# A decoder kernel in which the routing norm is finished one stage ahead and work moves between engines

**Profile.** How to read it: one execution, slowest core, us unless ns; L and a number is a source line. 1 busy time by engine, 2 the same in 40 slices (tenths; PEclk the granted TensorE clock), 3 DMA queues, 4 the chain that set the end, 5 groups by cost and what they waited for, 6 DMA issues and landing times. The chain is left out here.

```text
span 2005.8 us, 34014 instructions
## 1 busy us (share of the span) xinstructions
PE 1727.1 (86%) x10987; PEld 1382.7 (69%) x10988; DVE 1266.2 (63%) x2355; ACT 762.6 (38%) x1944; POOL 1046.7 (52%) x994
## 2 busy tenths in 40 slices
PE   5989995776997999999999578876999998688994
PEld 4777773665997999999999444434666665476773
DVE  6555655867224566556665469973677766488775
ACT  2243345732112323332333234433555565434431
POOL 3455574522777999888910376712334321655540
PEclk8999997888998999999999789986999999799997
DMA  7970102012557777777744454402000000200000
GB/s 268 396 279 17 38 22 80 21 51 76 209 209 228 241 237 243 239 222 229 237 137 137 157 160 125 132 19 85 1 2 1 2 2 4 104 6 17 22 16 26
DMA packets 107713, 235.63 MB, mean 117 GB/s; under 512 B 12848, under 2 KB 19568, under 8 KB 107440
## 3 DMA queue, kind: packets, MB, share of 16 engines
q1 hardware_dynamic: 75120, 135.12, 19.6%
q0 software_dynamic: 27360, 89.68, 14.2%
q10 hardware_dynamic: 5088, 8.84, 1.2%
HBM read 133.46 MB, written 100.14 MB: 116 GB/s over the span
## 5 line engine op out<-in xcount | busy, mean ns | idle before, releaser
L1640 PE MATMUL bank<-r_up_hi,r_xt_hi 128*128 x508 | 182.5, 359 | 0.0
L1642 PE MATMUL bank<-r_up_lo,r_xt_hi 128*128 x508 | 171.6, 338 | 0.0
L1641 PE MATMUL bank<-r_up_hi,r_xt_lo 128*128 x508 | 170.9, 336 | 0.0
L2290 ACT ACTIVATE e_prob<-bank,e_neg_top 128x128 f32<-128x128 f32 (+3 forms) x256 | 131.7, 525 | 101.3 <-DVE e_neg_top L2442 95.8
L2442 DVE TENSOR_REDUCE e_neg_top<-bank 128x2 f32<-128x256 f32 (+3 forms) x128 | 104.1, 823 | 66.5 <-PE bank L2353 64.2
L1709 DVE TENSOR_TENSOR r_ht_lo<-bank,r_ht 128x128 fp32r<-128x128 f32 x127 | 37.0, 291 | 165.1 <-ACT r_ht L1597 165.1
L1137 POOL DMA_INDIRECT x_slots<-c_xn,c_slot_i x96 | 93.9, 978 | 80.8 <-DVE c_slot_i L1384 51.9
L1825 POOL DMA_INDIRECT d_picked<-y_slots,c_slot_i x96 | 107.3, 1117 | 27.9 <-issue 27.9
L2363 PE MATMUL bank<-ident,e_prob 128*128 128x128 f32 x640 | 107.8, 290 | 11.1 <-DVEq L2464 4.2
L1597 ACT CAST r_ht<-bank 128x256 fp32r<-128x256 f32 x127 | 47.3, 373 | 181.9 <-PE bank L1650 181.9
L1591 ACT ACTIVATE r_act_g<-bank 128x192 f32<-128x192 f32 x127 | 42.1, 332 | 166.4 <-PE bank L1642 166.4
(11 more groups left out here) (403 smaller groups left out, 5293.9 us busy)
## 6 DMA issues: line engine op xcount, KB each, us to landing
r_rows<-x_slots SPq DMA_DIRECT2D x127, 256.0 KB, 3.3
y_slots<-r_y SPq DMA_DIRECT2D x127, 256.0 KB, 2.8
x_slots<-c_zeros SPq DMA_DIRECT2D x15, 2048.0 KB, 19.0
c_up_raw<-in_wg_all_dram POOLq DMA_DIRECT2D x15, 384.0 KB, 4.1
c_up_raw<-in_wu_all_dram POOLq DMA_DIRECT2D x15, 384.0 KB, 4.7
r_up_raw<-in_wg_all_dram POOLq DMA_DIRECT2D x15, 384.0 KB, 4.5
r_up_raw<-in_wu_all_dram POOLq DMA_DIRECT2D x15, 384.0 KB, 4.8
rounded_context<-a_w_raw ACTq DMA_DIRECT2D x16, 256.0 KB, 2.0
```

What stands on the lines that cost most here:

```text
L1640: nc.tensor.matmul(out, xt_hi[:, u.slot(2), c], hi, start=c == 0, stop=False)
L1641: nc.tensor.matmul(out, xt_lo[:, u.slot(2), c], hi, start=False, stop=False)
L1642: last = nc.tensor.matmul(out, xt_hi[:, u.slot(2), c], up_lo[:, k, c, :].rearrange("p a n -> p (a n)"), start=False, stop=c == EC - 1)
L2290: nc.scalar.activation(prob[:, u % 2, j, 0:cols], bank[j][:, 0:cols], ACT.Exp, bias=neg_top[:, PLACE[t] % 4, h:h + 1], accum_out=total[:, ...
```

**Timings so far.**

| | before |
|---|---|
| median of 3 executions | 2005.15 us (2004.35 to 2009.08) |
| the profiled execution's own time | 2007.54 us |
| its span | 2005.8 us |
| mean granted TensorE clock | 0.926 |
| busy PE / DVE / ACT / POOL | 1727.1 / 1266.2 / 762.6 / 1046.7 us |

**Task.**

```python
x = x + attention(layernorm(x))                       # stage A
x = x + xattn(layernorm(x), ctx)                      # stage B
x = x + ffn(layernorm(x), gate_w, wg, wu, wd, ...)    # stages C, R, D
...                                                   # layer 1: attention, attention, feed-forward

def xattn(x, weight):                 # fp8 e4m3 rounding in blocks of 128
    xq = quant_dequant_act_1x128(x)   # q = fp8(xb * 448 / amax), back times amax / 448
    wq = quant_dequant_weight_128x128(weight)
    return einsum('emk,enk->emn', xq, wq)

def ffn(h, ...):
    scores = sigmoid(h @ gate_w); top 6 of 32 experts for each token
    routed = sum over the 6 of weight * (silu(h wg) * (h wu)) wd
    shared = silu(h @ sg) * (h @ su) @ sd
    return routed + shared
```

**Change tried.** In stage B, ScalarE scales a pair ahead of the four first context copies, dequantises pair 0 one step sooner, and VectorE's splits of the first context banks come after its maxima and powers of that step. The moments, reciprocal deviation and shift for stage C are computed at the end of stage B, in three parts (after tiles 8, 14 and 16). In stage C ScalarE normalises, three tiles ahead, with scale and bias; the gate's copy and remainder come later in the streams of ScalarE and VectorE, and TensorE awaits the gate only at the first gate product. GpSimd, not VectorE, computes the remainders of the shared expert's weights.

```diff
--- before.py
+++ after.py
@@ -93,6 +93,7 @@
         self.neg_half = self.sb("neg_half", [P, NT])
         self.warm = self.sb("warm", [P, 2])
         self.eps = self.sb("eps", [P, 1])
+        self.shift = self.sb("x_shift", [P, NT])
 
     def sb(self, name, shape, dt=F32):
         return self.inner.enter_context(self.nc.sbuf_tensor(name, shape, dt))
@@ -753,10 +754,11 @@
         PAIRS = NT // 2
         RING = 6
         parts = (range(0, 2), range(2, 8), range(8, NT))
+        next_parts = (range(0, 8), range(8, 14), range(14, NT))
         w = sb("b_w", [P, 2, KB, E])
         wt_hi = sb("b_wt_hi", [P, 2, KB, E], F32R)
         wt_lo = sb("b_wt_lo", [P, 2, KB, E], F32R)
-        shift = sb("b_shift", [P, NT])
+        shift = core.shift
         rows = sb("b_rows", [P, RING, 2, E])
         magic = sb("b_magic", [P, 2, 2 * E])
         amax = sb("b_amax", [P, RING, 2 * KB])
@@ -770,6 +772,8 @@
         added, rounded, deq_done = sem("b_added"), sem("b_rounded"), sem("b_deq_done")
         wt_ps, wt_hi_done, wt_done = sem("b_wt_ps"), sem("b_wt_hi_done"), sem("b_wt_done")
         xt_ps, xt_hi_done, xt_done = sem("b_xt_ps"), sem("b_xt_hi_done"), sem("b_xt_done")
+        next_moments, next_shifted, next_rstd = sem("b_next_moments"), sem("b_next_shifted"), sem("b_next_rstd")
+        next_shift = sem("b_next_shift")
         o_ps, x_done, stats_done, dve_step = sem("b_o_ps"), sem("b_x_done"), sem("b_stats_done"), sem("b_dve_step")
 
         def w_bank(n):
@@ -809,6 +813,12 @@
                     pool.wait_ge(added, p + 1)
                     nc.gpsimd.tensor_tensor(pair_rows(p), pair_rows(p), magic[:, p % 2], ALU.subtract).then_inc(rounded, 1)
                 core.clear_used()
+                for n, part in enumerate(next_parts):
+                    cols = slice(part.start, part.stop)
+                    pool.wait_ge(next_moments, part.stop)
+                    nc.gpsimd.tensor_scalar(core.rstd[:, cols], core.moments[:, cols, 1], LN_EPS, None, ALU.add).then_inc(next_shifted, 1)
+                    pool.wait_ge(next_shifted, n + 1)
+                    nc.gpsimd.tensor_tensor(core.rstd[:, cols], core.rstd[:, cols], core.neg_half[:, cols], ALU.pow).then_inc(next_rstd, 1)
 
             @block.scalar
             def _(act):
@@ -852,11 +862,13 @@
                     nc.scalar.copy(xt_hi[:, i % 4], by_chunk(x_bank(i)[:])).then_inc(xt_hi_done, 1)
 
                 for j in range(-5, PAIRS):
+                    if 0 <= j + 3 < PAIRS:
+                        scale(j + 3)
                     if j == -3:
                         for n in range(KB):
                             split_w(n)
-                    if 0 <= j + 3 < PAIRS:
-                        scale(j + 3)
+                    if j == -2:
+                        dequantize(0)
                     if j + 5 < PAIRS:
                         normalize(j + 5)
                     if j == -1:
@@ -867,7 +879,7 @@
                             split_w(i + KB)
                         if 0 <= i < NT - 2:
                             split_x(i + 2)
-                    if 0 <= j + 2 < PAIRS:
+                    if 0 < j + 2 < PAIRS:
                         dequantize(j + 2)
 
             @block.tensor
@@ -960,14 +972,24 @@
                     nc.vector.tensor_tensor(core.x[:, i], core.x[:, i], o_bank(i)[:], ALU.add).then_inc(x_done, 1)
                     dve.wait_ge(x_done, i + 1)
                     nc.vector.bn_stats(core.stats[:, i, :], core.x[:, i]).then_inc(stats_done, 1)
+                    if i + 1 in (8, 14, NT):
+                        finish(next_parts[(8, 14, NT).index(i + 1)])
+
+                def finish(part):
+
+                    for t in part:
+                        dve.wait_ge(stats_done, t + 1)
+                        nc.vector.bn_aggr(core.moments[:, t, :], core.stats[:, t, :]).then_inc(next_moments, 1)
+
+                def finish_shift():
+                    dve.wait_ge(next_rstd, 3)
+                    nc.vector.scalar_tensor_tensor(out=shift[:], in0=core.moments[:, :, 0], scalar=-1.0, in1=core.rstd[:],
+                                                   op0=ALU.mult, op1=ALU.mult).then_inc(next_shift, 1)
 
                 for n in range(3):
                     moments(n)
                 make_shift(0)
                 for j in range(-5, PAIRS):
-                    if j == -3:
-                        for n in range(KB):
-                            split_w(n)
                     if j == -1:
                         split_x(0)
                         split_x(1)
@@ -982,12 +1004,16 @@
                             split_w(i + KB)
                         if 0 <= i < NT - 2:
                             split_x(i + 2)
+                    if j == -3:
+                        for n in range(KB):
+                            split_w(n)
                     if j == -5:
                         make_shift(1)
                     if j == -4:
                         make_shift(2)
                 add(NT - 1)
-                dve.wait_ge(stats_done, NT)
+                finish_shift()
+                dve.wait_ge(next_shift, 1)
     core.end_phase()
 
 
@@ -1043,7 +1069,6 @@
     core.inner = inner
     with inner:
         sb, sem = core.sb, core.sem
-        dve_stats, pool_stats, rstd_ready = core.norm_stats("c")
         bank = core.banks
         GT = 4
         NGRP = NT // GT
@@ -1130,7 +1155,15 @@
             def _(pool):
                 nc.gpsimd.memset(gate_hi[:].bitcast(F32), 0.0).then_inc(gate_zero, 1)
                 nc.gpsimd.memset(gate_lo[:].bitcast(F32), 0.0).then_inc(gate_zero, 1)
-                pool_stats(pool)
+
+                def split(e):
+                    pool.wait_ge(up_hi_done, e + 1)
+                    nc.gpsimd.tensor_tensor(up_lo[:, e], up_raw[:], up_hi[:, e].bitcast(F32), ALU.subtract).then_inc(up_done, 1)
+                    pool.wait_ge(down_hi_done, e + 1)
+                    nc.gpsimd.tensor_tensor(down_lo[:, e], down_raw[:], down_hi[:, e].bitcast(F32), ALU.subtract).then_inc(down_done, 1)
+
+                for e in range(SHARED):
+                    split(e)
                 for t in range(NT):
                     pool.wait_ge(slot_done, t // GT + 1)
                     for k in range(TOPK):
@@ -1142,11 +1175,16 @@
 
             @block.scalar
             def _(act):
-                act.wait_ge(loaded_gate, NLOAD)
-                act.wait_ge(gate_zero, 2)
-                nc.scalar.copy(gate_hi[:, :, 0:NX], gate[:]).then_inc(gate_hi_done, 1)
-                nc.scalar.copy(ones_b[:], ones).then_inc(masks_done, 1)
-                nc.scalar.copy(upper_b[:], upper).then_inc(masks_done, 1)
+                def normalize(t):
+                    nc.scalar.activation(xn[:, t], core.x[:, t], ACT.Identity, scale=core.rstd[:, t:t + 1], bias=core.shift[:, t:t + 1])\
+                        .then_inc(xn_done, 1)
+
+                def tables():
+                    act.wait_ge(loaded_gate, NLOAD)
+                    act.wait_ge(gate_zero, 2)
+                    nc.scalar.copy(gate_hi[:, :, 0:NX], gate[:]).then_inc(gate_hi_done, 1)
+                    nc.scalar.copy(ones_b[:], ones).then_inc(masks_done, 1)
+                    nc.scalar.copy(upper_b[:], upper).then_inc(masks_done, 1)
 
                 def xt(t):
                     act.wait_ge(xt_ps, t + 1)
@@ -1169,8 +1207,14 @@
                     act.wait_ge(down_loaded, 16 * (e + 1))
                     nc.scalar.copy(down_hi[:, e], down_raw[:]).then_inc(down_hi_done, 1)
 
+                for t in range(3):
+                    normalize(t)
                 for t in range(NT):
+                    if t + 3 < NT:
+                        normalize(t + 3)
                     xt(t)
+                    if t == 1:
+                        tables()
                     if t % GT == 1 and t > GT:
                         lanes_of(t // GT - 1)
                     if t % GT == 2 and t > GT:
@@ -1207,8 +1251,6 @@
 
             @block.tensor
             def _(pe):
-                pe.wait_ge(gate_done, 1)
-
                 def x_transpose(t):
                     pe.wait_ge(xn_done, t + 1)
                     if t >= 2:
@@ -1219,6 +1261,8 @@
 
                 def lanes_of(g):
                     pe.wait_ge(xt_done, GT * (g + 1))
+                    if g == 0:
+                        pe.wait_ge(gate_done, 1)
                     if g >= 2:
                         pe.wait_ge(lane_done, g - 1)
                     tok = slice(GT * g, GT * (g + 1))
@@ -1310,27 +1354,12 @@
 
             @block.vector
             def _(dve):
-                dve_stats(dve)
-                dve.wait_ge(gate_hi_done, 1)
-                nc.vector.tensor_tensor(gate_lo[:, :, 0:NX], gate[:], gate_hi[:, :, 0:NX].bitcast(F32), ALU.subtract).then_inc(gate_done, 1)
-                dve.wait_ge(rstd_ready, 1)
-                dve.wait_ge(loaded_gate, NLOAD)
                 steps = Count(dve, dve_step)
-
-                def normalize(t):
```

(18 more changed lines are left out.)

**Forecast.** No engine alone was taken to bound the changed stretches: TensorE waits for a chain through ScalarE, VectorE and GpSimd. Head -1.6, hand-over -2.9 and routing -1.0 sum to -5.5 us, giving 1999.6 us, range 1993.5 to 2004.5.

**Effect.** New time over old: 0.9968, so close to no change.

| | before | after |
|---|---|---|
| median of 15 executions each, taken in turn | 2006.68 us | 2000.37 us |
| lowest to highest | 2004.35 to 2009.08 us | 1992.57 to 2004.82 us |
| ratio, 95% interval | | 0.9968 [0.996, 0.9977] |
| profiled execution: own time, span | 2007.54, 2005.8 us | 2002.64, 2000.9 us |
| its granted clock | 0.926 | 0.925 |

The kernel became 6.3 us faster (0.32%), against 5.5 us forecast from 2005.15 us. Its times scatter more: over 12 us instead of 5.

A forecast was written before the change was run, and what follows sets the result against it.

The forecast's parts named there:

- Head of the cross-attention stage: Cross-attention stage's start: scaling pair 0 first lets GpSimd round it about 5 us sooner; first product 1.6 us sooner.
- new wait at the third context bank: Cross-attention head: VectorE's splits come later, so a wait of about 2.5 us arises, counted within the 1.6 us.
- Hand-over between the stages: Around the barrier before routing: last tiles' statistics add about 1.5 us, first transpose needs one normalisation; net about -2.9 us.
- Routing: Routing's first part: VectorE loses 8.4 us of normalisations and 5.9 us of splits, ScalarE gains 16 normalisations; -1 us.
- GpSimd's splits of the shared expert's weights: Routing: 2.35 us for 1024 columns, about 3.5 us for 1536, finished before they are needed.
- the other side: Routing: VectorE's small operations stretch beside GpSimd's splits, ScalarE's pacing stalls TensorE; costing 7 us, 2007 us; slower 0.05.
- ScalarE as the pacer: Routing: with 16 normalisations of 0.76 us ScalarE paces at about 1.3 us a tile, VectorE 1.2 us plus splits.
- VectorE's relief: Routing: VectorE, at 36.7 of 42 us, loses 8.4 us of normalisations and 5.9 us of splits; gain less, -1 us.
- Carried to the end: Whole kernel: all of the -5.5 us lies ahead of the scatter, which follows the slot computation, so should reach the end.

**Why the prediction was right in sum and wrong at one term.**

The change made the kernel 6.3 us faster (0.9968 [0.996, 0.9977]); 5.5 us had been forecast. The main cause that the traces show is that two waits of TensorE became shorter: the one ahead of the first product of the cross-attention stage by 2.1 us, and the one between that stage's last product and the first transpose of the routing stage by 3.0 us. They account for 5.1 us; how much of the rest, and of the total, is scatter between builds stays open, as told below.

- **Head of the cross-attention stage, forecast -1.6 us.** The prediction had ScalarE scale the first pair ahead of its context copies, so that the first product comes sooner, less a new wait at the third context bank. Right in mechanism. The profile has stage start to first product at 25.0 instead of 27.1 us, and the new wait (2.5 us forecast) measured 2.3. All five profiled kernels with the new order have 25.0 us, all three without it 27.1 or 27.2. With the new order alone, the stretch from first to last product did not grow (71.9 against 72.8 us), so the lead was kept; that kernel was 2.6 us faster (0.9987 [0.9977, 0.9998]), but kernels with no instruction moved came out as much below the kernel before, so this total proves little.
- **Hand-over between the stages, forecast +1.5 us before the barrier, -2.9 us net.** Right. From the last product to the next stage's first instruction it took 3.9 instead of 2.3 us, and from the last product to the first transpose 4.8 instead of 7.8 us; all four profiles of kernels with the new hand-over have 4.8, all four without it 7.8. It was not tried alone. The gain is that a power over 16 columns (2.93 us) and the gate's copy no longer stand ahead of the first normalisation, while two columns' power (0.71 us) does.
- **Routing, from its first transpose to the first slot number, forecast -1.0 us.** This is the step that failed in the profile: 52.9 instead of 50.7 us, +2.2. The prediction added up GpSimd's splits of the shared expert's weights, found them done before they are needed, and left their effect on VectorE out of the sum, though it named VectorE's stretching beside GpSimd as the other side. In the profile the mask of the first expert choice, on VectorE, took 4.30 instead of 0.96 us because it began 0.04 us after GpSimd's 3.53 us weight remainder. With that remainder held until the second choice, and all else left, the mask took 0.96 us, TensorE's wait at that point 0.97 instead of 4.22 us, routing 49.4 us, and the kernel 1996.1 us (0.9955 [0.9942, 0.9968]). The two kernels run alike up to tile 9 and part at tile 10, 3.2 us apart. So without the collision routing is 1.2 us shorter than before, close to the forecast; as three other profiles with the routing code of before had 50.4 to 52.4 us, that closeness may be luck. The Trainium skill, "SBUF — State Buffer", "Who interferes with whom", calls the port pair that VectorE shares with GpSimd an exclusive lock, and says that a VectorE instruction with two SBUF inputs contends with a GpSimd instruction that reads SBUF, as here, and that issue order decides who blocks. The trace agrees: 4.30 us when the mask came second; 0.96 us when it came 0.33 us first, and then GpSimd's remainder took 3.98 instead of 3.53 us.
- **ScalarE as the pacer, 1.3 us a tile.** Right for the first tiles only. A normalisation took 0.81 us, not 0.76, ScalarE had no gap in the first 11 us, and tile 9 was transposed 16.8 us after tile 0 instead of 15.0, in the kernel after and with the remainder held alike. So ScalarE's load, the gate's copies included, costs 1.8 us up to there; this is read from the traces and was not tried alone. From tile 9 to 11 VectorE's relief wins 3.4 us (5.3 instead of 8.7 us) where nothing collides. Beyond, ScalarE is no pacer: over the whole stretch it was busy for 30.7 of 52.9 us and waited up to 3.9 us at a time for TensorE's gate products.
- **Carried to the end.** The prediction let all of the gain reach the end of the kernel, as it lies ahead of the scatter. The profiled executions agree: first slot to the end took 1519.6 us before and 1520.1 after. Over the eight profiles this stretch took 1516.3 to 1523.6 us, so a few microseconds given back there would not be seen.

Whether the collision happens is decided by tenths of a microsecond, and the start of GpSimd's remainder hangs on a weight load by DMA (ScalarE's rounding ahead of it waited 0.40 us for that load). With the same instructions and another address for one small tensor, the mask came first, the stretch took 49.6 us, and nothing was lost. That an unlucky and a lucky order alternate between executions would help to explain why the times spread over 12 us; it was seen in one profile each and not counted, so it is only argued.

What the sum of stretches does not settle: with collision the three terms give -2.1 - 3.0 + 2.2 = -2.9 us, without it -2.1 - 3.0 - 1.2 = -6.3 us. The measured -6.3 fits the second, but that may be luck. The kernel before with only a 64-byte tensor's place changed, no instruction moved, took 2000.7 against 2006.0 us (0.998 [0.9969, 0.999]) at a mean granted clock of 0.9296 against 0.9267; with an unused 64-byte tensor instead it was 0.999 [0.9979, 1.0001]; and the work of the kernel after, at the addresses of before, gave 0.9985 [0.9973, 0.9997], half the gain. One line through the 114 executions whose clock is on record, the traced ones left out, with a level for each kernel, has 1.28 us (standard error 0.11) less for each 0.001 of mean granted clock; at equal clock the kernel after is 3.2 us (standard error 0.6) below before. So about half of the 6.3 us goes with a higher granted clock. Nor is all of the other half safely the change's: on the same line the two kernels with no instruction moved lie 1.2 and 1.8 us (standard errors 0.7 and 0.6) below before, and the work of the kernel after at the addresses of before 2.1 us (0.6). Whether the moved work, the addresses or chance raised the clock stays open: in the trace of the kernel after the clock was also low where TensorE had just waited (0.51 behind the 4.22 us wait), and the two kernels that tested the address alone differ. That the forecast total came true within 1 us is therefore in part luck; what is shown is the 5.1 us of shorter waits and the collision.

Nor were the 2.4 us which the profiled execution gained before the cross-attention stage a gain of the change: the attention stage's code is the same, and it ended between 324.3 and 329.6 us in eight profiles.

**What to carry to other kernels.**

Before handing work to GpSimd, list which VectorE instructions with two SBUF inputs can fall beside it: here the cost was not GpSimd's slowness but nearly its whole duration (3.3 of 3.53 us) added to a VectorE instruction on the path, and a semaphore that starts the GpSimd work after that instruction costs little if the result is needed late (here 2000.4 to 1996.1 us, measured in different sets and with overlapping intervals; the stretch itself became 3.5 us shorter). Two inputs are not the only case. In the kernel before, a scaling of 8 columns by a constant, with one input, took 2.15 us beside GpSimd's rounding, where the median of that line is 0.17 us:

```profile
345.20 2.34 POOL L810 TENSOR_TENSOR b_rows<-b_rows,b_magic 128x1024 f32<-128x1024 f32 x1
345.42 2.15 DVE L938 TENSOR_SCALAR b_inv<-b_inv 128x8 f32<-128x8 f32 x1
```

Norm statistics of the next stage can be finished in parts at the end of the stage before, so that only the last tiles' share stands at the barrier. Before a gain of 0.3% is put down to a schedule, split the two traces into stretches and check that the untouched ones stand still: here an untouched stage alone differed by 2.4 us between two profiles.
